# Attention units in another order, with their first steps inside the last two row blocks of the FFN loop

**Profile.** One profiled execution on the slowest core, in us unless ns is written; L12 is line 12 of the kernel. 1 busy time (PEld: TensorE's weight loads), 2 busy tenths in 40 slices (PEclk: granted clock), 3 DMA queues, 4 the chain that ended last, 5 costly groups with the idle time before them and its releaser, 6 DMA issues.

```text
span 1289.5 us, 21901 instructions
## 1 busy us (share of the span) xinstructions
PE 1191.6 (92%) x7114; PEld 943.3 (73%) x7114; DVE 919.0 (71%) x1826; ACT 761.9 (59%) x1768; POOL 618.7 (48%) x612
## 2 busy tenths in 40 slices
PE   4899999999689999678899999999999999999996
PEld 3788888888534444356788888888888888888884
DVE  5678888877479998666766766676676666766762
ACT  3787777775378889654655545454554445545541
POOL 4224788887588775232333434433334344333331
PEclk9999999999899999888999999999999999999998
DMA  6465345433386764503010110010101100101000
GB/s 196 162 229 180 125 147 188 150 122 90 99 180 174 218 173 123 147 25 123 30 37 22 32 39 20 24 37 28 45 12 33 45 20 24 37 28 37 1 17 16
DMA packets 117991, 110.72 MB, mean 86 GB/s; under 512 B 67488, under 2 KB 82336, under 8 KB 117664
## 3 DMA queue, kind: packets, MB, share of 16 engines
q1 hardware_dynamic: 117920, 109.82, 28.9%
HBM read 71.00 MB, written 24.12 MB: 74 GB/s over the span
## 4 chain that ended last, share of the span: by engine, by line
PE 47%; DVE 11%; ACT 7%; issue 5%; SPq 2%; DMA 1%; POOL 1%; DVEq 0%; ACTq 0%
PE bank L2115 37%; PE bank L2160 3%; ACT pr L2030 2%; PE bank L2141 2%; ACT f_h L1429 2%; PE bank L1505 2%; PE bank L1494 1%; PE bank L1498 1%; DVE s_nmax L1772 1%; DVE f_h L1205 1%; SPq L1125 1%; DVE a_xln L1741 1%; DVE a_xo L1799 1%; DVE qT_lo L1765 1%; DVE f_hmax L1211 1%
## 5 line engine op out<-in xcount | busy, mean ns | idle before, releaser
L2030 ACT ACTIVATE pr<-bank,s_nbias,q_scale 128x256 f32<-128x256 f32 x256 | 141.2, 561 | 150.3 <-DVE s_nbias L1778 150.2
L1940 POOL TENSOR_TENSOR pr<-pr,p_rden 128x512 f32<-128x512 f32 x64 | 99.0, 1547 | 193.5 <-DVE p_rden L1782 193.5
L1929 POOL TENSOR_TENSOR q_sq<-q_raw 128x512 f32<-128x512 f32 x64 | 67.8, 1060 | 162.0 <-ACT q_raw L2018 162.0
L1790 DVE TENSOR_TENSOR pT_lo<-bank,pT_hi 128x512 fp32r<-128x512 f32 x128 | 82.5, 686 | 53.8 <-ACT pT_hi L2039 53.7
L440 DVE SCALAR_TENSOR_TENSOR D<-bank,D 128x384 f32<-128x384 f32 x128 | 70.2, 553 | 61.8 <-PE bank L963 53.5
L2115 PE MATMUL bank<-wo_hi,oT_hi 128*128 128x512 f32 x256 | 105.8, 413 | 8.8 <-DVE wo_lo L1726 6.8
L2115 PE MATMUL bank<-wq_hi,a_xT_hi 128*128 128x512 f32 x256 | 106.7, 417 | 5.7 <-DVE a_xT_lo L1745 5.7
L1936 POOL TENSOR_TENSOR q_scale<-q_me,neg_half 128x4 f32<-128x4 f32 x64 | 65.0, 1015 | 79.9 <-DVE q_me L1761 79.9
L2115 PE MATMUL bank<-wo_lo,oT_hi 128*128 128x512 f32 x256 | 102.6, 401 | 0.0
L2115 PE MATMUL bank<-pool_r,a_xT_hi 128*128 128x512 f32 x256 | 102.3, 400 | 0.0
L2115 PE MATMUL bank<-wq_hi,a_xT_lo 128*128 128x512 f32 x256 | 102.0, 398 | 0.0
(11 more groups left out here) (291 smaller groups left out, 3708.3 us busy)
## 6 DMA issues: line engine op xcount, KB each, us to landing
w_stage<-in_L_ffn_w SPq DMA_DIRECT2D x48, 512.0 KB, 4.0
w_int_scratch<-w_stage_int SPq DMA_DIRECT2D x24, 256.0 KB, 2.3
x_res<-in_x SPq DMA_DIRECT2D x8, 512.0 KB, 6.2
ctx_in<-in_ctx SPq DMA_DIRECT2D x8, 512.0 KB, 5.7
kT_scratch<-kT_out SPq DMA_DIRECT2D x8, 512.0 KB, 3.5
v_scratch<-v_out SPq DMA_DIRECT2D x8, 512.0 KB, 4.6
planes<-in_L_ffn_pweight SPq DMA_DIRECT2D x16, 256.0 KB, 3.2
planes<-in_L_ffn_nweight SPq DMA_DIRECT2D x16, 256.0 KB, 3.6
```

What stands on the lines that cost most here:

```text
L1790: dve.tensor_tensor(pT_lo[:, j, :], psP[j][:], pT_hi[:, j, :].bitcast(F32), ALU.subtract).then_inc(s["p_lo"], 1)
L1929: pool.tensor_tensor(q_sq[:], q_raw[:], q_raw[:], ALU.mult).then_inc(s["q_sq"], 1)
L1940: pool.tensor_tensor(pr[:, GH // 2:], pr[:, GH // 2:], rden[:, GH // 2:].unsqueeze(2).to_broadcast([P, GH // 2, S]), ALU.mult).then_inc(s[ ...
L2030: last = act.activation(pr[:, h, :], psS[h // 2][:, (h % 2) * S:(h % 2 + 1) * S], ACT.Exp, bias=nbias[:, h:h + 1], scale=q_scale[:, p, h:h ...
```

**Timings so far.**

| | us |
|---|---|
| median of 3 runs | 1290.65 (1289.7 to 1293.12) |
| profiled execution: time | 1291.26 |
| profiled execution: span | 1289.5 |
| PE busy | 1191.6 (92%) |
| PEld busy | 943.3 (73%) |
| DVE busy | 919.0 (71%) |
| ACT busy | 761.9 (59%) |
| POOL busy | 618.7 (48%) |

**Computes.**

```python
# 1: x += tanh(g_xattn[0]) * mlstm(layernorm(x), ctx, ctx)
# 2: ternary-weight FFN with 8-bit activations
def bitlinear(x, w):                       # w rounded to -1, 0, 1 times a scale
    xn = rmsnorm(x)
    xq = quantise(xn, 127 / max(abs(xn)))  # round per row
    return xq @ quantise_ternary(w).T
h = silu(bitlinear(x, w1)) * bitlinear(x, w2)     # 2048 wide
x = x + tanh(g_ffn[0]) * bitlinear(h, w3)
# 3: cross attention, 16 query heads of 128, 4 key/value heads
q = rms_norm(layernorm(x) @ Wq, q_norm_w)
k = rms_norm(ctx @ Wk, k_norm_w); v = ctx @ Wv
p = softmax(q @ k.T / 128 ** 0.5)
x = x + tanh(g_xattn[1]) * ((p @ v) @ Wo)
# 4: linear layer whose weight is summed from 4 sigmoid planes
W = einsum("oin,n->oi", sigmoid(pweight) - sigmoid(nweight), exps * sigmoid(mask)) * scale
x = x + tanh(g_ffn[1]) * (layernorm(x) @ W.T + bias)
```

**Change tried.**

1. **Order in a unit (all 64).** VectorE does `q_low` and `k_low` before `normalised` (the layer norm of a later tile), `v_low` after it, and `residual` before the softmax normalisation instead of after it. Keys and values get semaphores of their own.
2. **Wo in the first four units.** `w_high` and `w_low` of a `Wo` part move from the unit's end to its middle, ahead of `exps` and `normalise` of the next unit. `Wo`'s rows are laid out rotated by one group.
3. **The seam.** The FFN loops stop one or two blocks early; the last ones are written out with attention's first steps between theirs: layer norm of tile 0 in block 14, its transpose (into bank 7) and halves in block 15. Tiles 0 and 1 are read from `core.x` in SBUF instead of from the scratch. TensorE does the last `down` after `q_turn(1)` instead of before `q_turn(0)`. ScalarE runs a one-column Exp early.
4. **Buffers.** `wq_hi` is split in `wq_first` and `wq_rest`, and small FFN and attention tiles change places, so that what is written early lies over what is dead.

The core of the diff (renamed semaphores in their uses, `return` lines and the like are left out):

```diff
--- before.py
+++ after.py
@@ -1074,20 +1075,19 @@
     veps, amax, ms, ms_eps, m, rm, cq = (sb("f_" + n, [P, 1]) for n in ("veps", "amax", "ms", "ms_eps", "m", "rm", "cq"))
     rstd, r2 = sb("f_rstd", [P, 2]), sb("f_r2", [P, 2])
     sa, sbb, s_sq = sb("f_sa", [P, 4]), sb("f_sb", [P, 4]), sb("f_s_sq", [P, 4])
+    hmax, hss = sb("f_hmax", [P, 2, 2]), sb("f_hss", [P, 2, NSL])
+    hm, hs, he, r3, rb, m3, rm3, c3 = (
+        sb("f_" + n, [P, 1]) for n in ("hm", "hs", "he", "r3", "rb", "m3", "rm3", "c3"))
+    out_s = sb("f_out_s", [P, 2])
+    sb("f_pad", [P, FFN_PAD])
     xc, y = sb("f_xc", [P, 2, E]), sb("f_y", [P, E])
     xqT = sb("f_xqT", [P, 2, EC, P], BF16)
     sil = sb("f_sil", [P, 2, SL])
     h = sb("f_h", [P, 2, FF])
+    planes = sb("planes", [P, 2, 2, PLANE_COLS])
+    halves = sb("plane_halves", [P, PLANE_COLS // NBITS, 2])
     hq = sb("f_hq", [P, FF], BF16)
     hT = sb("f_hT", [P, 2, FC, P], BF16)
-    hmax, hss = sb("f_hmax", [P, 2, 2]), sb("f_hss", [P, 2, NSL])
-    hm, hs, he, r3, rb, m3, rm3, c3 = (
-        sb("f_" + n, [P, 1]) for n in ("hm", "hs", "he", "r3", "rb", "m3", "rm3", "c3"))
-    out_s = sb("f_out_s", [P, 2])
-
-
-    planes = sb("planes", [P, 2, 2, PLANE_COLS])
-    halves = sb("plane_halves", [P, PLANE_COLS // NBITS, 2])
     wsum = sb("plane_sum", [P, EC * E])
 
     NUP = 3
...
+        def store_planes():
             sp.wait_ge(s["plane_sum"], NT)
             sp.dma_start(core.wsum_d, wsum[:]).then_inc(s["plane_out"], 16)
+
+        def stored():
             turn_n(NT - 1)
             sp.wait_ge(s["stored"], 16 * NT)
             sp.wait_ge(s["plane_out"], 16)
             sp.wait_ge(s["bias_out"], 16)
 
-        return last_row_block
+        for n in range(NT - 1):
+            row_block(n)
+        return row_block, store_planes, stored
 
 
...
@@ -1581,12 +1578,27 @@
     v_next = nc.alloc_sbuf_tensor_at("v_next", [P, TPB, NKV, HD], F32, offset=room[0] - NKV * S * 4)
     q_raw, q_sq = sb("q_raw", [P, GH, HD]), sb("q_sq", [P, GH, HD])
     qT_hi, qT_lo = (sb(n, [P, GH, P], F32R) for n in ("qT_hi", "qT_lo"))
+    pr = sb("pr", [P, GH, S])
     pT_hi, pT_lo = (sb(n, [P, TPB, GH * P], F32R) for n in ("pT_hi", "pT_lo"))
-    pr = sb("pr", [P, GH, S])
     oT_hi, oT_lo = (sb(n, [P, GH, P], F32R) for n in ("oT_hi", "oT_lo"))
     x_out = sb("a_xo", [P, 2, E])
+    q_ss, q_me, q_rs = (sb(n, [P, GH]) for n in ("q_ss", "q_me", "q_rs"))
+    b_stats, b_four = sb("b_stats", [P, 6]), sb("b_four", [P, 4])
+    b_mv, b_veps, b_rstd = b_four[:, 0:2], b_four[:, 2:3], b_four[:, 3:4]
+    q_scale = sb("q_scale", [P, 2, GH])
+    nmax, nbias, den, rden = (sb(n, [P, GH]) for n in ("s_nmax", "s_nbias", "p_den", "p_rden"))
+    warm = sb("exp_warm", [P, 1])
+
+    def wq_hi(c):
+
+        return wq_first[:] if c == 0 else wq_rest[:, c - 1]
+
+    def wo_rows(g):
+
+        return slice(GH * ((g + 1) % NKV), GH * ((g + 1) % NKV) + GH)
 
     psQ, psT, psS, psP, psO, psY = core.bank[0], core.bank[1], core.bank[2:4], core.bank[4:6], core.bank[6], core.bank[7]
+    first_xT = core.bank[7]
     W_TURNS_IN_T = 0
     W_TURNS = {4: (0, 1), 5: (2,), 6: (3,)}
 
...
@@ -1624,6 +1636,16 @@
         if isinstance(b, int) and b == 0:
             return k_in[:, g, :], v_in[:, :, g, :]
         return k_next[:, g, :], v_next[:, :, g, :]
+
+    def x_rows(n, p):
+
+        if isinstance(n, int) and n < TPB:
+            return core.x[:, n, :]
+        return x_in[:, p, :]
+
+    def xT_bank(n):
+
+        return first_xT if isinstance(n, int) and n == 0 else psT
 
     def ahead(b, k, d, last):
...
-        load_x(0, 0)
         load_kv_first()
-        load_x(1, 1)
-        last_row_block()
+        row_block(NT - 1)
+        store_planes()
+        row_block(NT)
+        stored()
         load_residual(0, 0)
         for g in range(2, NKV):
             sp.wait_ge(s["w_lo"], NKV + g - 1)
             load_wo(core, sp, g).then_inc(s[f"wo_in{g % 2}"], 16)
         load_residual(1, 1)
 
-        sp.wait_ge(s["kv_lo"], 2 * NKV)
+        sp.wait_ge(s["k_lo"], NKV)
+        sp.wait_ge(s["v_lo"], NKV)
         sp.dma_start(b_wsum[:], core.wsum_d.rearrange("p (c n) -> p c n", c=EC)).then_inc(s["b_win"], 16)
         load_x(2, 0)
...
@@ -1837,9 +1863,15 @@
             n3 = ahead(b, k, 3, last)
             if n3 and n3[1] % NKV == 0:
                 x_low(tile_of(*n3))
+            if first and k < NKV:
+                if k == 0:
+                    dve.wait_ge(f["bias_out"], 16)
+                w_low(NKV + k)
             if first:
                 for c in W_TURNS.get(k, ()):
                     last_low(c)
+            if m is not None and k % NKV == 0:
+                residual(m, p)
             if m is not None and k % NKV == 2:
                 y_low(m)
             if m is not None and k % NKV == 3:
@@ -1857,22 +1889,16 @@
             between(b, k, last, first)
             if n1:
                 normalise(u + 1)
-            m4 = ahead(b, k, NKV, last)
-            if k % NKV == 0 and m4:
-                normalised(tile_of(*m4), m4[1] // NKV)
-            if not (first and k == 0) and k % NKV == 0:
-                residual(tile_of(b, k) - 1, 1 if k == 0 else 0)
             o_low(u)
             if n2:
                 q_low(u + 2)
                 if n2[1] < NKV:
-                    kv_low(*n2)
-            if first and k < NKV:
-                if k == 0:
-                    dve.wait_ge(f["plane_out"], 16)
-                    dve.wait_ge(f["bias_out"], 16)
-                w_low(NKV + k)
-            m5 = ahead(b, k, NKV + 1, last)
+                    k_low(*n2)
+            m4, m5 = ahead(b, k, NKV, last), ahead(b, k, NKV + 1, last)
+            if k % NKV == 0 and m4:
+                normalised(tile_of(*m4), m4[1] // NKV)
+            if n2 and n2[1] < NKV:
+                v_low(*n2)
             if k % NKV == NKV - 1 and m5:
                 norm(tile_of(*m5), m5[1] // NKV)
             if m is not None and k % NKV == 0:
@@ -1881,30 +1907,56 @@
                 y_normalised(m, p)
 
         product, h_maximum, h_sums, h_scale, h_cast, ffn_residual = ffn
-        product(NT - 1, 3)
-        h_maximum(NT - 1, 1)
-        h_sums(NT - 1, 1)
+        n = NT - 2
+        product(n - 1, 3)
+        h_maximum(n - 1, 1)
+        h_sums(n - 1, 1)
+        product(n, 0)
         norm(0, 0)
-        h_scale(NT - 1, 1)
+        product(n, 1)
+        h_scale(n - 1, 1)
+        h_maximum(n, 0)
+        product(n, 2)
         normalised(0, 0)
-        h_cast(NT - 1, 1)
-        ffn_residual(NT - 2, 0)
+        h_cast(n - 1, 1)
+        ffn_residual(n - 2, 0)
+
+        n = NT - 1
+        product(n - 1, 3)
+        h_maximum(n - 1, 1)
+        h_sums(n - 1, 0)
+        product(n, 0)
+        product(n, 1)
+        h_scale(n - 1, 0)
+        h_maximum(n, 0)
+        product(n, 2)
+        x_low(0)
+        norm(1, 1)
+        h_cast(n - 1, 0)
+        ffn_residual(n - 2, 1)
+
+        product(n, 3)
+        h_maximum(n, 1)
+        h_sums(n, 1)
         w_low(0)
-        x_low(0)
+        h_scale(n, 1)
+        k_low(0, 0)
+        k_low(0, 1)
         w_low(1)
-        dve.wait_ge(f["hT1"], 16 * NT // 2)
-        kv_low(0, 0)
+        h_cast(n, 1)
+        ffn_residual(n - 1, 0)
+        q_low(0)
+        dve.wait_ge(f["plane_out"], 16)
+        q_stats(0, 0)
         w_low(2)
-        q_stats(0, 0)
-        ffn_residual(NT - 1, 1)
-        q_low(0)
+        row_max(0, 0)
         w_low(3)
-        q_stats(1, 1)
-        row_max(0, 0)
         normalise(0)
         q_low(1)
-        kv_low(0, 1)
-        norm(1, 1)
+        ffn_residual(n, 1)
+        v_low(0, 0)
+        q_stats(1, 1)
+        v_low(0, 1)
         for k in range(U):
...
@@ -1968,14 +2020,19 @@
             if mt is not None and k % NKV == 1:
                 y_bias(mt, p)
 
+        h_norm(NT - 3)
         norm(0)
+        sum_planes(NT - 2, 0)
+        h_norm(NT - 2)
+        sum_planes(NT - 1, 1)
+        norm(1)
+        h_norm(NT - 1)
         q_square(0)
         q_power(0, 0)
         q_square(1)
         scale_probs(0)
         q_power(1, 1)
         q_square(2)
-        norm(1)
         for k in range(U):
             unit(0, k, False, True)
...
@@ -2062,6 +2124,10 @@
             p_high(u)
             if n3 and n3[1] % NKV == 0:
                 x_high(tile_of(*n3))
+            if first and k < NKV:
+                if k == 0:
+                    act.wait_ge(f["stored"], 16 * NT)
+                w_high(NKV + k)
             if first:
                 for c in W_TURNS.get(k, ()):
                     last_high(c)
...
+                    k_high(*n2)
+                    v_high(*n2)
             if n3:
                 q_copy(u + 3)
-            if first and k < NKV:
-                if k == 0:
-                    act.wait_ge(f["stored"], 16 * NT)
-                w_high(NKV + k)
-
+
+        n = NT - 1
+        square(n - 1, 3)
+        silu(n, 0)
+        silu(n, 1)
+        square(n, 0)
+        x_high(0)
```

(123 more changed lines are left out.)

13 lines of the change are left out of this document (5 added, 8 removed).

**Predicted.** TensorE bounds attention, so only its gaps and the half-clock stretches after them can be won: seam 10, Wo halves 8 and loop 11 us sum to 29, and 1290.7 less 29 gives 1262 us, range 1252 to 1276.

**After the run.** New time over old: 0.9656, so faster.

The changed kernel takes 1246.51 us (median of 4 runs, 1246.33 to 1246.92) against 1290.61 us for the kernel before (now the median of 4 runs): 44.1 us less, a ratio of 0.9656 with a 95% interval of 0.9639 to 0.9672. The forecast was 1262 us, with 1252 to 1276 as its range.

What follows compares the result with a forecast made beforehand.

Steps and rivals of the forecast that it cites:

- The loop: Steady attention loop: once a batch TensorE waits for low key half (8.6 us) and query halves (3.7); 11 of 12.3 us won.
- The Wo halves: First attention batch: TensorE's 6.8 us of waits for them and about 2 us of half clock; 8 us won.
- the clock behind them: First batch: matmuls behind the waits for the Wo halves run partly at half clock, estimated at 2 us.
- The seam: FFN to attention: store and load (5.8 us) leave the chain, first probability transpose at about 558 instead of 568.4; 10 us.
- The two doubts: Wo work ahead of the exponentials may delay the next probability transpose; last FFN blocks may stretch, h_cast standing behind attention steps.
- The forecast's other side: Inserted steps delay FFN's last transposes and first four units' exponentials about 3 us each, plus half clock: 1295 us; slower 0.03.

**Why the prediction had the direction and not the size.**

The main cause of the 44.1 us is that TensorE pauses less, and so runs less at half clock: its idle time fell from 98 to 69 us and its mean granted clock rose from 0.977 to 0.985. In attention it had paused for low halves that VectorE wrote late, at the seam between FFN and attention for a layer norm behind a store and a load, and for the FFN's last `down` product, whose input is a late transposed store.

The gain comes in three parts: the order inside the attention unit (17.3 us return when it alone is put back), the place of the `Wo` halves in the first four units (13.4 us, between a run with both put back, 1277.29 us, and one with the order alone put back, 1263.84 us), and the seam with its buffers (12.8 us, from 1290.12 us, which the kernel before took beside these runs, to the 1277.29 us with both others put back). That these three make 43.5 us follows from how they are taken, each from where the last ended. The independent check is the `Wo` halves put back alone: from the first mark of attention to the last, that trace is 11.5 us longer than the changed kernel's, the one with the order put back 19.0, and the one with both 30.7. The forecast named the three places, in the right direction, and gave them 11, 8 and 10 us; each was too small, and 1246.5 us lies below the range of 1252 to 1276.

- **The loop: forecast 11 us, measured 17.3 us.** The step that failed was to price it by the total of TensorE's waits, 12.3 us (8.6 for the low key half, 3.7 for the low query half), and then to discount that. Unit for unit, the second of a batch went from 11.8 to 10.1 us and the sixth from 10.8 to 10.1, 2.4 of the 2.6 us by which a batch of 87.2 us became shorter. From the second batch to the last mark it is 18.0 us between the traces of the two kernels; with the order alone put back 16.8 us of it return, and 2.2 us more in the first batch, mostly half clock. The waits say 12.3 us because each starts at the modelled end of a matmul, which lies after the time at which the next one would have started: a wait of 1.39 us stands for a unit 1.69 us longer, one of 0.40 us for 0.70. Over the 13 waits that is 3.9 us. About 2 us more lie in units in which no such wait was listed.
- **Why VectorE was late there.** The forecast put it down to a layer norm and a residual ahead of the low halves. For the layer norm that is half of it. In its old place, behind the softmax normalisation, it ran beside GpSimd's half of that normalisation and took 1.26 us instead of 0.54. With it alone put back there the kernel took 1255.9 us. In that run TensorE's scores started 0.59 us later behind the transposes than in the changed kernel (1.38 against 0.79 us), less than the 0.73 us that the company cost the norm. So at 0.54 us the norm would have fitted there (an estimate from these durations). Moved further forward, ahead of the normalisation and still ahead of all low halves, where GpSimd is idle and VectorE has time to spare, it left the kernel at 1248.1 us and the loop's units unchanged. So what cost was mainly its company, not its rank. In the kernel before, the residual stood there too, and the low key half ran into GpSimd's next instruction: at the turn at 1025 us that half ended 2.22 us later against the transposes than in the changed kernel. An estimate from the rows: 1.15 us of it is GpSimd's company (0.73 for the norm, 0.42 for the key half), the rest the own time of norm and residual. The changed kernel has 0.59 us to spare there (its key half ends 0.65 us ahead of the scores, and where they wait for it they start 0.06 us behind it), which leaves the 1.63 us by which TensorE's scores came later.

  The Trainium skill, "SBUF — State Buffer", section "Who interferes with whom", says that VectorE and GpSimd share a port pair under an exclusive lock: a `tensor_scalar` in a two-port mode can take it, and an instruction with two inputs in SBUF contends with a GpSimd instruction that reads SBUF. The trace agrees: the norm (1.26 us) and the key and value halves (up to 1.07 and 1.26 us instead of 0.42) were held until 0.3 us after the GpSimd instruction had ended, while the query and p@v halves, which read one input from PSUM, took 0.68 us in the same company.
- **The Wo halves: forecast 8 us, measured 13.4 us by medians and 12.7 us by units three to five of the two kernels (42.6 against 29.9 us).** The waits, 6.8 us, were right. The steps that failed are the clock behind them, put at 2 us, and a wait that was not counted. In the kernel before, after each of the two waits of 2.5 to 2.6 us, 18 matmuls took 5.8 to 6.0 us instead of 4.14, 3.5 us in all. And there was a wait of 1.9 us in the fifth unit, for the low halves of stage 4's weight; it is there in each trace with the `Wo` halves late and in none of the others. The three make 12.2 us.
- **The seam: forecast 10 us, measured 12.8 us.** Removing the store and load (5.8 us) and half clock in the first query projection were rightly named. The forecast had the projection start at 538 us, perhaps at half clock, which would end it at 543.5. It ran from 539.9 to 542.9 at the full clock. The first row maxima came at 549.1 us, and the first probability transpose at 555.2 instead of 558. The step that failed is a term without a price of its own: the FFN's last `down` product, now behind the second query transpose. With it alone put back the kernel took 1255.2 us, 8.6 us more, as the product waits for a transposed store that lands at 546.7 us and then takes 6.39 us, mostly at half clock. The first probability transpose then starts at 564.15 us, against 568.42 in the kernel before and 555.24 in the changed one. So without that move some 4 us of the seam's gain would be left, and the 5.8 us of store and load would not all have shown.
- **The two doubts.** The `Wo` work ahead of the exponentials delays nothing that shows: the third and fourth unit take 9.67 us, as short as any full unit of the loop. The stretching of the last FFN blocks is real but small: the second-last transposed store starts 2.0 us later than before (530.47 against 528.43), and its product is now what TensorE waits longest for at the seam (4.9 us). The forecast's other side, 1295 us, wanted delays of about 3 us for the exponentials of the first four units as well, and these did not come.

Open ends: buffers and seam were not told apart, as the early steps can't be undone without the buffers that they need. Of the seam only the `down` product was put back alone, not the reading from SBUF or the early Exp. The residual was never put back alone; with norm and residual back the kernel took 7.9 us more than with the norm alone (1263.84 against 1255.94 us). And one run, with the `Wo` halves alone put back (1262.9 us), lost 3.6 us more ahead of attention, of which no more is known than a granted clock of 0.98 instead of 1.00 in a stretch of stage 1.

**What to carry to other kernels.**

Price a pause of a busy TensorE by the distance between two equal marks in a unit with the pause and in one without it, not by the total of its waits: here 2.4 against 1.8 us a batch. Add what the matmuls behind it may take at half clock, as a range, and look for a second wait that the same backlog causes. When small VectorE steps stand ahead of what TensorE waits for, look at what GpSimd does in that moment. A step that reads and writes SBUF only can be moved to a time when GpSimd is idle, even an earlier one.

**What was not expected of the hardware.**

How long TensorE paused does not by itself tell whether half clock follows. Pauses of 1.39 us in the loop left the granted clock at 1.00. Between 1.9 and 2.6 us both happened, at the same place in nearly the same program. In the third and fourth unit of the kernel before, 2.51 and 2.60 us ahead of the `Wo` products were followed by half clock (18 matmuls in 5.96 and 5.79 us instead of 4.14). With the `Wo` halves alone put back, 2.48 us in the third unit was followed by 1.00 (4.38 us). Before the second unit's probability transposes, 2.18 us in the changed kernel was followed by a clock of 0.62 and then 0.50 for 3.7 us, and that unit took 11.70 us; 2.34 us, with the `down` product alone put back, by 1.00 and a unit of 10.12 us. In the fifth unit, 1.91 us in the kernel before was followed by 1.00, and 1.94 us with order and `Wo` halves both put back by 0.50. Where half clock followed a `Wo` wait, a pause nearly twice that of the loop cost about three times as much, 4.3 against 1.6 us. What decides between the two is not shown here.

The Trainium skill, "TensorE: Matmul & The Clock Gate", section "What's actually happening", says that there are just two levels, 1.2 and 2.4 GHz. By that, 5.96 us for 18 matmuls is a mix of both, and the trace agrees: in the kernel before, the granted clock is 0.51 in the first 1.8 us of them and 1.00 in the last.

A `tensor_tensor` of VectorE on 128x256 from SBUF, 0.42 us alone, took 1.26 us beside a GpSimd square of 1.18 us: three times as long, for a start 0.2 us after GpSimd's. The key half, started 0.14 us ahead of the same square, took 0.41 us.
